# Experts of a two-layer model: 31 blocks of 256 rows and nine plain float32 tiles of 128 rows in place of 39 blocks

## The chip, the cores and the metric

The kernel runs on one core of one Trainium2 chip. The metric is the device time of one execution in microseconds (us); lower is better.

## The reference

Two layers act in sequence on x of shape (4, 1024, 256), each step with a residual and a layer norm: causal linear attention with decay, a mixture of experts, sparse attention that keeps 32 scores per row, and a feed-forward network in blockwise FP4. The change concerns the experts:

```python
probs = softmax(x @ gate_w.T)                  # 4096 tokens, 8 experts
w, idx = top_k(probs, 2); w = w / sum(w)       # each token goes to two experts
for each expert (gup, dn, ce):
    g, u = split(x @ gup.T, 2)                 # gup 2048 x 256
    acc += ce[:, None] * (silu(g) * u @ dn.T)  # dn 256 x 1024
```

## The kernel before

The stages run one behind the other, each in a block of its own (linear attention, experts, combine, sparse attention, FP4 network). While the linear attention runs, GpSimd scatters every token's row into `dispatch` in DRAM, each of the eight experts with a region of its own. At the end of that stage `BlockPlan` (L206) cuts the regions into blocks of 256 rows: on VectorE it counts the blocks of each expert, and for each of 39 blocks finds the first row (`blk_row`) and the expert (`blk_weight`), then turns `slot_of` (where each token's output will lie) from region rows to block rows (L286 to L292). SyncE fills the tail behind each region with 256 rows of zeros (L298). 39 is the most that 8,192 assignments over eight experts can need; all 39 are always computed.

`stage_experts` (L1026) computes one block as follows. SyncE loads the block's rows (`xs`, 256 KB, L1086) and its expert's weights (`up_raw` in two halves of 1 MB, L1094; `down_raw`, 1 MB, L1098). Products in float32 are made of three passes: every operand is cut into a rounded part (`_hi`, type fp32r) and the rest (`_lo`), and TensorE forms hi*hi, hi*lo and lo*hi. ScalarE makes `up_hi` and `down_hi` (L1177, L1195), GpSimd `up_lo` and `down_lo` (L1327, L1334); ScalarE and VectorE cut the turned rows (L1184, L1236) and the hidden values (L1190, L1242). On TensorE, `up` (L1121) runs over four groups, each of two 128-wide tiles m: twelve matmuls into a gate bank (128 weights by 256 rows each, L1136 to L1139), twelve into an up bank. ScalarE takes tanh of the gate bank (L1203), VectorE forms silu and the product (L1289, L1294). Then TensorE turns the next block's rows (four transposes, L1117), and `down` (L1143) makes 48 matmuls of 256 columns (L1154 to L1158). ScalarE copies the result out and stores it (L1215, L1220). The weights of block i+1 are loaded and cut while block i is computed.

VectorE also rounds the FP4 network's weights in the first 36 blocks: three matrices (k), four pieces each, nine steps per piece, three steps behind each block (`round_fp4`, L1246; `some`, L1302).

## Time and profile before

| | us |
|---|---|
| median of three runs | 2058.48 |
| lowest and highest of them | 2057.01 and 2063.15 |
| the profiled execution, its own time | 2059.27 |
| span of its trace | 2057.4 |
| granted TensorE clock, mean share of full speed | 0.964 |

The trace covers the profiled execution but for 1.87 us around it. PE is TensorE's matmuls and PEld its weight loads, DVE is VectorE, ACT ScalarE, POOL GpSimd, SP SyncE. A matmul's row gives its start and a modelled duration; since matmuls are pipelined, the pace of a stream is the distance between starts, not the duration. Experts take the stretch from 544 to 1282 us.

### The profile page before, as it was taken

How to read it: one execution, taken by the hardware profiler on the slowest of the kernel's cores; microseconds unless marked ns; L12 is line 12 of the kernel's file. 1: busy time of each engine (PE TensorE's matmuls, PEld its weight loads, DVE VectorE, ACT ScalarE, POOL GpSimd, SP SyncE). 2: the span in 40 equal slices, each digit the busy share in tenths (PEclk: the TensorE clock that was granted, in tenths of full speed). 3: DMA queues.
4: the chain of work that ended last, by engine and by line, in shares of the span. 5: the costliest groups of instructions: out<-in, count | busy, mean ns of one | idle time of the engine just before them, and what ended most of it. 6: DMA issues, size and time to landing. Idle time of an engine off the chain costs nothing. (4 is left out here: it accounts for less than half of the span.)

```text
span 2057.4 us, 33918 instructions
## 1 busy us (share of the span) xinstructions
PE 1826.3 (89%) x11480; PEld 1537.6 (75%) x11480; DVE 1429.9 (70%) x3030; ACT 879.9 (43%) x1425; POOL 1228.4 (60%) x860
## 2 busy tenths in 40 slices
PE   5999999998389999999999998588888885799997
PEld 4778877777389999999999998465555554566665
DVE  4677666766356666666666664577999995688885
ACT  4232233231155666656666664233444433344443
POOL 2335444454567778777778775761444443488886
PEclk9999999999599999999999999799999997899999
DMA  2001101000656665565655663320000000000000
GB/s 87 11 21 42 42 31 32 32 22 34 194 209 207 201 208 194 194 209 194 214 192 194 206 198 113 96 72 0 0 1 1 1 0 0 0 11 21 10 21 21
DMA packets 58901, 181.83 MB, mean 88 GB/s; under 512 B 6471, under 2 KB 36167, under 8 KB 43847
## 3 DMA queue, kind: packets, MB, share of 16 engines
q1 hardware_dynamic: 42070, 153.84, 22.5%
q0 software_dynamic: 6144, 16.79, 2.6%
q10 hardware_dynamic: 10608, 10.23, 1.4%
q8 instruction: 41, 0.67, 0.1%
q14 instruction: 38, 0.30, 0.0%
HBM read 155.66 MB, written 25.17 MB: 88 GB/s over the span
## 5 line engine op out<-in xcount | busy, mean ns | idle before, releaser
L1327 POOL TENSOR_TENSOR up_lo<-up_raw,up_hi 128x1024 fp32r<-128x1024 f32 x156 | 373.7, 2408 | 52.7 <-ACT up_hi L1177 51.0
L1334 POOL TENSOR_TENSOR down_lo<-down_raw,down_hi 128x2048 fp32r<-128x2048 f32 x39 | 180.9, 4639 | 126.8 <-ACT down_hi L1195 126.8
L1289 DVE SCALAR_TENSOR_TENSOR silu<-tanh,gate_ps 128x512 f32<-128x512 f32 x156 | 107.3, 688 | 204.7 <-ACT tanh L1203 204.7
L1136 PE MATMUL up_ps<-x_hi,up_hi 128*128 128x256 f32 x624 | 185.6, 297 | 9.4 <-DVE h_lo L1242 7.2
L1136 PE MATMUL gate_ps<-x_hi,up_hi 128*128 128x256 f32 x624 | 177.4, 284 | 6.4 <-issue 6.4
L1177 ACT CAST up_hi<-up_raw 128x1024 fp32r<-128x1024 f32 x156 | 165.1, 1059 | 40.4 <-DMA up_raw<-in_gupT 40.4
L1154 PE MATMUL y_ps<-down_hi,h_hi 128*128 128x256 f32 x624 | 180.4, 289 | 0.0
L1139 PE MATMUL up_ps<-x_hi,up_lo 128*128 128x256 f32 x624 | 177.3, 284 | 0.0
L1138 PE MATMUL up_ps<-x_lo,up_hi 128*128 128x256 f32 x624 | 177.2, 284 | 0.0
L1138 PE MATMUL gate_ps<-x_lo,up_hi 128*128 128x256 f32 x624 | 177.2, 284 | 0.0
L1156 PE MATMUL y_ps<-down_lo,h_hi 128*128 128x256 f32 x624 | 177.0, 284 | 0.0
L1158 PE MATMUL y_ps<-down_hi,h_lo 128*128 128x256 f32 x624 | 177.0, 284 | 0.0
L1139 PE MATMUL gate_ps<-x_hi,up_lo 128*128 128x256 f32 x624 | 176.8, 283 | 0.0
L1203 ACT ACTIVATE tanh<-gate_ps 128x512 f32<-128x512 f32 x156 | 93.5, 599 | 143.0 <-PE gate_ps L1139 143.0
L1294 DVE SCALAR_TENSOR_TENSOR up_ps<-silu,up_ps 128x512 f32<-128x512 f32 x156 | 108.5, 696 | 48.9 <-PE up_ps L1139 46.4
L1136 PEld LDWEIGHTS up_ps<-x_hi,up_hi 128*128 128x128 f32 x624 | 119.8, 192 | 24.6 <-DVE h_lo L1242 23.1
L1658 PE MATMUL out_ps<-v,keptT 128*128 128x256 f32 x512 | 127.3, 405 | 8.9 <-ACT keptT L1603 8.9
L1136 PEld LDWEIGHTS gate_ps<-x_hi,up_hi 128*128 128x128 f32 x624 | 120.5, 193 | 6.8 <-issue 6.8
L1658 PEld LDWEIGHTS out_ps<-v,keptT 128*128 128x128 f32 x512 | 101.3, 203 | 30.1 <-issue 16.0
L1138 PEld LDWEIGHTS gate_ps<-x_lo,up_hi 128*128 128x128 f32 x624 | 120.5, 193 | 0.0
L1139 PEld LDWEIGHTS gate_ps<-x_hi,up_lo 128*128 128x128 f32 x624 | 120.5, 193 | 0.0
L1154 PEld LDWEIGHTS y_ps<-down_hi,h_hi 128*128 128x128 f32 x624 | 120.3, 193 | 0.1
(328 smaller groups left out, 5263.5 us busy)
## 6 DMA issues: line engine op xcount, KB each, us to landing
up_raw<-in_gupT SPq DMA_DIRECT2D x78, 1024.0 KB, 5.4
down_raw<-in_downT SPq DMA_DIRECT2D x39, 1024.0 KB, 4.8
xs<-dispatch SPq DMA_DIRECT2D x39, 256.0 KB, 2.7
expert_out<-y_out ACTq DMA_DIRECT2D x39, 256.0 KB, 4.8
xT<-in_xT SPq DMA_DIRECT2D x8, 512.0 KB, 3.4
xin<-in_x SPq DMA_DIRECT2D x8, 512.0 KB, 3.8
out<-rows SPq DMA_DIRECT2D x8, 512.0 KB, 2.9
dispatch<-zero_rows SPq DMA_DIRECT2D x9, 256.0 KB, 2.0
```

The lines of the kernel that those rows point to most:

```text
L1136: nc.tensor.matmul(out, up_hi[:, m, cols], x_hi[:, d, :], start=(d == 0), stop=False)
L1138: nc.tensor.matmul(out, up_hi[:, m, cols], x_lo[:, d, :], start=False, stop=False)
L1139: mm = nc.tensor.matmul(out, up_lo[:, m, cols], x_hi[:, d, :], start=False, stop=(d == KD - 1))
L1154: nc.tensor.matmul(out, h_hi[:, m, cols], down_hi[:, m, :], start=(m == 0), stop=False)
L1156: nc.tensor.matmul(out, h_hi[:, m, cols], down_lo[:, m, :], start=False, stop=False)
L1158: mm = nc.tensor.matmul(out, h_lo[:, m, cols], down_hi[:, m, :], start=False, stop=(m == NMF - 1))
L1177: nc.scalar.copy(up_hi[:, n * G:(n + 1) * G, :], up_raw[:, n * G * PIECE:(n + 1) * G * PIECE].rearrange("p (m n) -> p m n", m=G)).then_inc ...
L1289: nc.vector.scalar_tensor_tensor(out=silu[:, n % 2, :], in0=tanh[:, n % 2, :], scalar=1.0, in1=gate_ps[n % 2][:, :], op0=ALU.add, op1=ALU. ...
L1294: nc.vector.scalar_tensor_tensor(out=up_ps[n % 2][:, :], in0=silu[:, n % 2, :], scalar=0.5, in1=up_ps[n % 2][:, :], op0=ALU.mult, op1=ALU. ...
L1327: nc.gpsimd.tensor_tensor(up_lo[:, tiles, :], up_raw[:, n * G * PIECE:(n + 1) * G * PIECE].rearrange("p (m n) -> p m n", m=G), up_hi[:, ti ...
L1334: nc.gpsimd.tensor_tensor(down_lo[:, :, :], down_raw[:, :].rearrange("p (m n) -> p m n", m=NMF), down_hi[:, :, :].bitcast(F32), ALU.subtra ...
L1658: mm = nc.tensor.matmul(out_ps[:, :], keptT[:, n, :], g.v[:, n * B + t % B, :], start=(n == 0), stop=(n == NC - 1))
```

## The change

The rows of the experts are now cut into 31 blocks of two 128-row tiles and nine single tiles. `BlockPlan` counts tiles: each expert takes as many whole pairs as it has, and a tile left over, or one beyond the 31st pair, goes to a single. The blocks run as before. The nine singles come behind them, unrolled, in plain float32: no operand is cut, and every matmul is one call on float32 tiles. A single's up phase has two halves, each with eight matmuls into a gate bank and eight into an up bank (128 weights by 128 rows); its down phase has eight matmuls (128 rows as weights, 256 columns). The weights of the singles rotate through three whole buffers. The second and third buffers, the turned rows and the hidden values lie where the `_hi` and `_lo` tiles of the blocks were. The last step of the plan (`slot_of`) moves to the head of VectorE's program in the experts (`find_rows`, ten operations). The zero tail is 128 rows. The third matrix of the FP4 rounding is spread over six of the last seven blocks and the first six singles. The diff, cut to its core:

```diff
-NBLK = (2 * B * SEQ + NE * (BLK - 1)) // BLK
+NSUB = (2 * B * SEQ + NE * (P - 1)) // P
+NS = NE + (NSUB - NE) % 2
+NBLK = (NSUB - NS) // 2
+NSLOT = NBLK + NS
...
+        issued(nc.vector.tensor_tensor(self.needed[:, :, :], g.count[:, :].unsqueeze(2).to_broadcast([P, NE, NT]),
+                                       g.tile_at[:, :].unsqueeze(1).to_broadcast([P, NE, NT]), ALU.is_gt))
...
-        is_expert = self.is_expert
-        chained(nc.vector.tensor_tensor(is_expert[:, :, :],
...
-        chained(nc.vector.tensor_reduce(self.moved[:, :], is_expert[:, :, :], AX.X, ALU.add))
-        chained(nc.vector.tensor_tensor(g.slot_of[:, :], g.slot_of[:, :], self.moved[:, :], ALU.subtract))
...
-            sp.dma_start(g.dispatch[bass.ds(r, BLK), :].rearrange("(p r) d -> p (r d)", p=P),
-                         g.zero_rows[:, :]).then_inc(self.zeroed, 16)
+            sp.dma_start(g.dispatch[bass.ds(r, P), :], g.zero_rows[:, 0:DM]).then_inc(self.zeroed, 16)
...
-        up_hi, up_lo = sb("up_hi", [P, NMF, PIECE], F32R), sb("up_lo", [P, NMF, PIECE], F32R)
-        down_hi, down_lo = sb("down_hi", [P, NMF, DM], F32R), sb("down_lo", [P, NMF, DM], F32R)
+        with ExitStack() as halves:
+            def half(name, shape):
+                return halves.enter_context(nc.sbuf_tensor(name, shape, F32R))
+            up_hi, up_lo = half("up_hi", [P, NMF, PIECE]), half("up_lo", [P, NMF, PIECE])
+            down_hi, down_lo = half("down_hi", [P, NMF, DM]), half("down_lo", [P, NMF, DM])
+            x_hi, h_hi = half("x_hi", [P, KD, BLK]), half("h_hi", [P, NMF, BLK])
+        up_one, up_two = sb("up_one", [P, NMF * PIECE]), sb("up_two", [P, NMF * PIECE])
+        down_one, down_two = sb("down_one", [P, NMF * DM]), sb("down_two", [P, NMF * DM])
+        x_single, h_single = sb("x_single", [P, 2, KD, P]), sb("h_single", [P, 2, NMF, P])
         xs = sb("xs", [P, TB, DM])
-        x_hi, x_lo = sb("x_hi", [P, KD, BLK], F32R), sb("x_lo", [P, KD, BLK], F32R)
+        x_lo, h_lo = sb("x_lo", [P, KD, BLK], F32R), sb("h_lo", [P, NMF, BLK], F32R)
...
+        xT1 = [x_single[:, s, :, :] for s in range(2)]
+        h1 = [h_single[:, s, :, :] for s in range(2)]
...
+        TURNS, GROUPS, OUTS, LOADS = NBLK * 2, NBLK * NG, NBLK * TB, NBLK * 16
...
+                def load_single(s):
+                    k = s % 3
+                    row = sp.value_load(g.blk_row[0:1, NBLK + s:NBLK + s + 1], min_val=0, max_val=NE * STR)
+                    sp.wait_ge(turned, TURNS + max(s * 2 - 2, 0))
+                    sp.dma_start(xs[:, s % 2, :], g.dispatch[bass.ds(row, P), :]).then_inc(xs1_in[s % 2], 16)
+                    weight = sp.value_load(g.blk_weight[0:1, NBLK + s:NBLK + s + 1], min_val=0, max_val=(NE - 1) * P)
+                    for half in range(2):
+                        if s == 0:
+                            sp.wait_ge(up_lo_done, GROUPS - NG + (half + 1) * NG // 2)
+                        elif s < 3:
+                            sp.wait_ge(up_full, GROUPS - NG + (half + 1) * NG // 2)
+                        else:
+                            sp.wait_ge(up_full, GROUPS + s * 2 - 6 + half + 1)
+                        tiles, cols = slice(half * HALF_M, (half + 1) * HALF_M), HALF_M * PIECE
+                        sp.dma_start(ups[k][:, tiles, :],
+                                     g.gupT[bass.ds(weight, P), half * cols:(half + 1) * cols].rearrange(
+                                         "p (m n) -> p m n", m=HALF_M)).then_inc(up1_in[k][half], 16)
+                    if s == 0:
+                        sp.wait_ge(down_lo_done, NBLK)
+                    else:
+                        sp.wait_ge(y_full, OUTS + max(s - 2, 0))
+                    sp.dma_start(downs[k], g.downT[bass.ds(weight, P), :].rearrange("p (m n) -> p m n", m=NMF)
+                                 ).then_inc(down1_in[k], 16)
+                for s in range(NS):
+                    load_single(s)
...
+                def turn_single(s):
+                    pe.wait_ge(xs1_in[s % 2], (0 if s % 2 else LOADS) + s // 2 * 16 + 16)
+                    if s:
+                        pe.wait_ge(x1_kept, s * 2)
+                    else:
+                        pe.wait_ge(x_lo_done, TURNS)
+                    for d in range(KD):
+                        nc.tensor.transpose(turn_ps[d][:, 0:P], xs[:, s % 2, d * P:(d + 1) * P],
+                                            g.ident[:, :]).then_inc(turned, 1)
+                def up_single(s):
+                    pe.wait_ge(x1_kept, s * 2 + 2)
+                    for half in range(2):
+                        if s % 3 == 0:
+                            pe.wait_ge(up1_in[0][half], LOADS + s // 3 * 16 + 16)
+                        elif half == 0:
+                            pe.wait_ge(up1_in[s % 3][half], s // 3 * 32 + 32)
+                        for k, (ps, full) in enumerate(((gate_ps, gate_full), (up_ps, up_full))):
+                            if k == 0:
+                                pe.wait_ge(gate_free, GROUPS + 2 + (s * 2 - 2 + half + 1 if s else 0))
+                            elif s:
+                                pe.wait_ge(h1_done, s * 2 - 2 + half + 1)
+                            else:
+                                pe.wait_ge(h_lo_done, GROUPS)
+                            for j in range(HALF_M):
+                                m = half * HALF_M + j
+                                for d in range(KD):
+                                    mm = nc.tensor.matmul(ps[half][:, j * P:(j + 1) * P],
+                                                          ups[s % 3][:, m, (d * 2 + k) * P:(d * 2 + k + 1) * P],
+                                                          xT1[s % 2][:, d, :], start=(d == 0), stop=(d == KD - 1))
+                            mm.then_inc(full, 1)
+                def down_single(s):
+                    pe.wait_ge(down1_in[s % 3], (0 if s % 3 else LOADS) + s // 3 * 16 + 16)
+                    pe.wait_ge(y_free, OUTS + max(s - 1, 0))
+                    for m in range(NMF):
+                        if m % HALF_M == 0:
+                            pe.wait_ge(h1_done, s * 2 + m // HALF_M + 1)
+                        mm = nc.tensor.matmul(y_ps[s % 2][:, 0:DM], h1[s % 2][:, m, :], downs[s % 3][:, m, :],
+                                              start=(m == 0), stop=(m == NMF - 1))
+                    mm.then_inc(y_full, 1)
                 def one(i, more, first=False):
                     up(i, first)
                     if more:
                         turn(i + 1)
+                    else:
+                        turn_single(0)
                     down(i)
                 turn(0)
                 blocks(pe, one)
+                for s in range(NS):
+                    up_single(s)
+                    if s + 1 < NS:
+                        turn_single(s + 1)
+                    down_single(s)
...
+                def keep_x(s):
+                    act.wait_ge(up_full, GROUPS + max(s * 2 - 2, 0))
+                    for d in range(KD):
+                        act.wait_ge(turned, TURNS + s * 2 + d + 1)
+                        nc.scalar.copy(xT1[s % 2][:, d, :], turn_ps[d][:, 0:P]).then_inc(x1_kept, 1)
+                def single(s):
+                    for half in range(2):
+                        act.wait_ge(gate_full, GROUPS + s * 2 + half + 1)
+                        act.wait_ge(gate_free, GROUPS + 2 + (s * 2 - 2 + half + 1 if s else 0))
+                        nc.scalar.activation(tanh[:, half, :], gate_ps[half][:, :], ACT.Tanh,
+                                             scale=0.5).then_inc(tanh_done, 1)
+                    if s + 1 < NS:
+                        keep_x(s + 1)
+                    act.wait_ge(stored, LOADS)
+                    if s >= 2:
+                        act.wait_ge(stored1[s % 2], (0 if s % 2 else LOADS) + s // 2 * 16)
+                    act.wait_ge(y_full, OUTS + s + 1)
+                    nc.scalar.copy(y_out[:, s % 2, :], y_ps[s % 2][:, 0:DM]).then_inc(y_free, 1)
+                    act.wait_ge(y_free, OUTS + s + 1)
+                    row = NBLK * BLK + s * P
+                    act.dma_start(g.expert_out[row:row + P, :], y_out[:, s % 2, :]).then_inc(stored1[s % 2], 16)
...
+                    else:
+                        keep_x(0)
...
+                def thirds(k, piece, third):
+                    for part in range(third * ROUND // 3, (third + 1) * ROUND // 3):
+                        round_fp4(k, piece, part)
...
+                def single(s):
+                    for half in range(2):
+                        dve.wait_ge(tanh_done, GROUPS + s * 2 + half + 1)
+                        if s:
+                            dve.wait_ge(h1_done, s * 2 - 2 + half + 1)
+                        nc.vector.scalar_tensor_tensor(out=silu[:, half, :], in0=tanh[:, half, :], scalar=1.0,
+                                                       in1=gate_ps[half][:, :], op0=ALU.add,
+                                                       op1=ALU.mult).then_inc(gate_free, 1)
+                        dve.wait_ge(up_full, GROUPS + s * 2 + half + 1)
+                        dve.wait_ge(gate_free, GROUPS + 2 + s * 2 + half + 1)
+                        dve.wait_ge(y_full, OUTS + max(s - 1, 0))
+                        nc.vector.scalar_tensor_tensor(out=h1[s % 2][:, half * HALF_M:(half + 1) * HALF_M, :],
+                                                       in0=by_tile(silu[:, half, :]), scalar=0.5,
+                                                       in1=by_tile(up_ps[half][:, :]), op0=ALU.mult,
+                                                       op1=ALU.mult).then_inc(h1_done, 1)
...
+                    is_expert, of_expert = (a[:, 0:2 * NT * NE].rearrange("p (a e) -> p a e", e=NE) for a in (wa, wm))
+                    chained(nc.vector.tensor_tensor(is_expert, g.expert_of[:, :].unsqueeze(2).to_broadcast([P, 2 * NT, NE]),
+                                                    g.iota8[:, :].unsqueeze(1).to_broadcast([P, 2 * NT, NE]),
+                                                    ALU.is_equal))
+                    for k, table in enumerate((g.held_rows, g.single_move, g.pair_shift)):
+                        chained(nc.vector.tensor_tensor(of_expert, is_expert,
+                                                        table[:, :].unsqueeze(1).to_broadcast([P, 2 * NT, NE]), ALU.mult))
+                        chained(nc.vector.tensor_reduce(moved[:, k, :], of_expert, AX.X, ALU.add))
+                    chained(nc.vector.tensor_tensor(moved[:, 0, :], g.slot_of[:, :], moved[:, 0, :], ALU.is_ge))
+                    chained(nc.vector.tensor_tensor(moved[:, 1, :], moved[:, 1, :], moved[:, 0, :], ALU.mult))
+                    chained(nc.vector.tensor_tensor(moved[:, 2, :], moved[:, 2, :], moved[:, 1, :], ALU.add))
+                    chained(nc.vector.tensor_tensor(g.slot_of[:, :], g.slot_of[:, :], moved[:, 2, :], ALU.subtract))
                 nc.vector.memset(silu[:, :, :], 0.0).then_inc(gate_free, 2)
...
+                find_rows()
                 rest_x(0)
                 some(0, 0)
                 with dve.Fori(1, PARTS) as piece:
                     some(0, piece)
-                for k in range(1, 3):
-                    with dve.Fori(0, PARTS) as piece:
-                        some(k, piece)
-                for i in range(9 * PARTS, NBLK - 1):
-                    one(i, True)
-                one(NBLK - 1, False)
+                with dve.Fori(0, PARTS) as piece:
+                    some(1, piece)
+                for i in range(6 * PARTS, NBLK):
+                    one(i, i < NBLK - 1)
+                    if i < 6 * PARTS + 6:
+                        thirds(2, (i - 6 * PARTS) // 3, i % 3)
+                for s in range(NS):
+                    single(s)
+                    if s < 6:
+                        thirds(2, 2 + s // 3, s % 3)
```

## Rows read from the trace of the kernel before

**Rows 1.** The page's first part: busy us, share of the span and instructions, whole execution.
```profile
PE 1826.3 (89%) x11480; PEld 1537.6 (75%) x11480; DVE 1429.9 (70%) x3030; ACT 879.9 (43%) x1425; POOL 1228.4 (60%) x860
```

**Rows 2.** Stretches: length, busy us per engine (instructions), granted clock, DMA share, GB/s.
```profile
582.00:1242.00 660.00, 657.84 (x5350) 643.57 (x5349) 417.31 (x612) 402.98 (x612) 510.82 (x181) 1.00 0.60 201
```

**Rows 3.** Timeline of TensorE: start us, duration us; two neighbours, then four blocks' first matmuls.
```profile
910.28 0.28 PE L1154 MATMUL y_ps<-down_hi,h_hi 128*128 128x256 f32 x1
910.40 0.28 PE L1156 MATMUL y_ps<-down_lo,h_hi 128*128 128x256 f32 x1
...
1206.78 0.28 PE L1136 MATMUL gate_ps<-x_hi,up_hi 128*128 128x256 f32 x1
...
1225.05 0.28 PE L1136 MATMUL gate_ps<-x_hi,up_hi 128*128 128x256 f32 x1
...
1243.16 0.28 PE L1136 MATMUL gate_ps<-x_hi,up_hi 128*128 128x256 f32 x1
...
1261.26 0.28 PE L1136 MATMUL gate_ps<-x_hi,up_hi 128*128 128x256 f32 x1
```

**Rows 4.** Timeline of SyncE's queue: the row loads of two blocks.
```profile
598.18 0.39 SPq L1086 DMA_DIRECT2D xs<-dispatch  x1
...
908.82 0.39 SPq L1086 DMA_DIRECT2D xs<-dispatch  x1
```

**Rows 5.** Timeline of TensorE in the linear attention: plain float32 matmuls.
```profile
302.58 0.44 PE L570 MATMUL av<-state,q_dec 128*128 128x130 f32 x2
302.86 0.56 PE L575 MATMUL av<-vaug,probs 128*128 128x65 f32 x4
303.25 0.67 PE L588 MATMUL st<-vaug,k_dec 128*128 128x130 f32 x4
303.67 0.48 PE L452 MATMUL pj<-wv_hi,xT_hi 128*128 128x512 f32 x1
...
336.73 7.07 PE L492 MATMUL pj<-woT,yT 128*128 128x256 f32 x32
343.74 0.49 PE L550 MATMUL sc<-qk 64*128 64x128 f32 x4
```

**Rows 6.** Weight loads: their timeline beside rows 5, then one group of them.
```profile
302.52 0.30 PEld L570 LDWEIGHTS av<-state,q_dec 128*128 128x128 f32 x2
302.75 0.53 PEld L575 LDWEIGHTS av<-vaug,probs 128*128 128x128 f32 x4
303.19 0.53 PEld L588 LDWEIGHTS st<-vaug,k_dec 128*128 128x128 f32 x4
303.65 0.19 PEld L452 LDWEIGHTS pj<-wv_hi,xT_hi 128*128 128x128 f32 x1
...
L588 PEld LDWEIGHTS st<-vaug,k_dec 128*128 128x128 f32 x256 | 33.8, 192 | 0.0
```

**Rows 7.** Timeline of TensorE: a block's transposes between its up and down phases.
```profile
907.93 0.28 PE L1139 MATMUL up_ps<-x_hi,up_lo 128*128 128x256 f32 x1
908.05 0.60 PE L1117 MATMUL turn_ps<-ident,xs 128*128 128x128 f32 x4
908.40 0.36 PE L1154 MATMUL y_ps<-down_hi,h_hi 128*128 128x256 f32 x1
```

**Rows 8.** Groups of VectorE, ScalarE: xcount, busy us, mean ns, idle us before.
```profile
L1294 DVE SCALAR_TENSOR_TENSOR up_ps<-silu,up_ps 128x512 f32<-128x512 f32 x156 | 108.5, 696 | 48.9 <-PE up_ps L1139 46.4
L1276 DVE TENSOR_TENSOR wa<-wa,wm 128x352 f32<-128x352 f32 x4 | 8.8, 2193 | 0.0
L1203 ACT ACTIVATE tanh<-gate_ps 128x512 f32<-128x512 f32 x156 | 93.5, 599 | 143.0 <-PE gate_ps L1139 143.0
L1215 ACT COPY y_out<-y_ps 128x256 f32<-128x256 f32 x78 | 29.1, 373 | 117.1 <-PE y_ps L1158 117.1
```

**Rows 9.** DMA issues: KB each, median us from issue to landing.
```profile
up_raw<-in_gupT SPq DMA_DIRECT2D x78, 1024.0 KB, 5.4
down_raw<-in_downT SPq DMA_DIRECT2D x39, 1024.0 KB, 4.8
xs<-dispatch SPq DMA_DIRECT2D x39, 256.0 KB, 2.7
```

**Rows 10.** Stretches as in rows 2: the busiest ones of the DMA.
```profile
545.00:570.00 25.00, 14.11 (x88) 13.39 (x88) 4.25 (x8) 7.97 (x10) 13.96 (x5) 0.69 0.95 291
905.00:907.00 2.00, 1.97 (x17) 1.77 (x16) 1.29 (x2) 0.85 (x2) 1.96 (x2) 1.00 0.93 393
```

**Rows 11.** Timeline around the first block: end of the plan, VectorE's first work, TensorE's.
```profile
534.24 0.69 DVE L291 TENSOR_REDUCE moved<-expu 128x64 f32<-128x512 f32 x1
534.96 0.23 DVE L292 TENSOR_TENSOR slot_of<-slot_of,moved 128x64 f32<-128x64 f32 x1
544.23 0.91 DVE L1310 MEMSET silu<- 128x1024 f32 x1 [9.04 <-PEq L429]
552.68 0.76 DVE L1236 TENSOR_TENSOR x_lo<-turn_ps,x_hi 128x256 fp32r<-128x256 f32 x2 [7.54 <-ACT x_hi L1184]
554.90 0.55 PE L1136 MATMUL gate_ps<-x_hi,up_hi 128*128 128x256 f32 x1 [6.40 <-issue]
```

**Rows 12.** Stretches as in rows 2: TensorE idle, then at work again.
```profile
567.90:575.10 7.20, 0.00 (x0) 0.00 (x0) 1.99 (x4) 3.67 (x6) 2.55 (x2) 0.70 0.84 348
575.20:580.50 5.30, 5.30 (x25) 5.30 (x26) 2.46 (x4) 2.78 (x5) 4.42 (x3) 0.50 0.07 13
```

More of the change, by code:

```diff
@@ L244, in chained, with over, number @@
             op.then_inc(self.step, 1)
+        def chained(op):
+            issued(op)
             dve.wait_ge(self.step, n)
+        def over(a, blocks):
+            return a.unsqueeze(1).to_broadcast([P, blocks, NE])
+        def number(lo, hi):
+            return g.blk_no[:, lo:hi].unsqueeze(2).to_broadcast([P, hi - lo, NE])
+        issued(nc.vector.tensor_tensor(self.needed[:, :, :], g.count[:, :].unsqueeze(2).to_broadcast([P, NE, NT]),
+                                       g.tile_at[:, :].unsqueeze(1).to_broadcast([P, NE, NT]), ALU.is_gt))
@@ L262, in on_vector @@
             last, reach = ends, 2 * reach
-        ends = last
-        chained(nc.vector.tensor_tensor(starts[:, :], ends, blocks[:, :], ALU.subtract))
-        chained(nc.vector.scalar_tensor_tensor(out=shift[:, :], in0=starts[:, :], scalar=-float(BLK),
-                                               in1=g.region[:, :], op0=ALU.mult, op1=ALU.add))
-        number = g.blk_no[:, :].unsqueeze(2).to_broadcast([P, NBLK, NE])
-        chained(nc.vector.tensor_tensor(past[:, :, :], number, over_blocks(ends), ALU.is_ge))
@@ L291, in on_vector @@
[L291 to L292 removed]
+        chained(nc.vector.tensor_tensor(edge[:, 0, :, :], edge[:, 1, :, :], parts[:, :, :], ALU.subtract))
+        issued(nc.vector.tensor_scalar(held[:, :, :], edge[:, :, 0, :], float(NBLK), None, ALU.min))
+        issued(nc.vector.tensor_tensor(past[:, 0:NBLK, :], number(0, NBLK), over(edge[:, 1, 0, :], NBLK), ALU.is_ge))
@@ new lines, in on_vector @@
+        chained(nc.vector.tensor_tensor(mine[:, 0:NBLK, :], number(0, NBLK), over(edge[:, 0, 0, :], NBLK), ALU.is_ge))
+        issued(nc.vector.scalar_tensor_tensor(out=single[:, :, :], in0=held[:, :, :], scalar=-2.0,
+                                              in1=edge[:, :, 1, :], op0=ALU.mult, op1=ALU.add))
+        chained(nc.vector.tensor_tensor(placed[:, :], held[:, 1, :], held[:, 0, :], ALU.subtract))
+        issued(nc.vector.tensor_tensor(past[:, NBLK:NSLOT, :], number(NBLK, NSLOT), over(single[:, 1, :], NS),
+                                       ALU.is_ge))
@@ new lines, in on_vector @@
+        issued(nc.vector.tensor_tensor(mine[:, NBLK:NSLOT, :], number(NBLK, NSLOT), over(single[:, 0, :], NS),
+                                       ALU.is_ge))
+        issued(nc.vector.scalar_tensor_tensor(out=g.held_rows[:, :], in0=placed[:, :], scalar=float(BLK),
+                                              in1=g.region[:, :], op0=ALU.mult, op1=ALU.add))
+        chained(nc.vector.scalar_tensor_tensor(out=g.pair_shift[:, :], in0=edge[:, 0, 0, :], scalar=-float(BLK),
+                                               in1=g.region[:, :], op0=ALU.mult, op1=ALU.add))
@@ new lines, in on_vector @@
+        issued(nc.vector.tensor_reduce(used[:, :], mine[:, :, :], AX.X, ALU.add))
+        issued(nc.vector.scalar_tensor_tensor(out=g.single_move[:, :], in0=one_shift[:, :], scalar=-float(NBLK * BLK),
+                                              in1=g.pair_shift[:, :], op0=ALU.add, op1=ALU.subtract))
+        issued(nc.vector.tensor_tensor(past[:, 0:NBLK, :], mine[:, 0:NBLK, :], over(g.pair_shift[:, :], NBLK),
+                                       ALU.mult))
+        chained(nc.vector.tensor_tensor(past[:, NBLK:NSLOT, :], mine[:, NBLK:NSLOT, :], over(one_shift[:, :], NS),
+                                        ALU.mult))
@@ L294, in on_sync @@
+        nc.vector.tensor_copy(g.blk_weight[:, :], owner[:, :])
+        issued(nc.vector.tensor_tensor(used[:, :], g.blk_base[:, :], used[:, :], ALU.mult))
+        chained(nc.vector.tensor_reduce(row[:, :], past[:, :, :], AX.X, ALU.add))
+        chained(nc.vector.tensor_tensor(row[:, :], row[:, :], used[:, :], ALU.add))
+        nc.vector.tensor_scalar(g.blk_row[:, :], row[:, :], float(NE * STR), None, ALU.add)
     def on_sync(self, sp, g):
@@ L1305, in some @@
                         one((k * PARTS + piece) * 3 + third, True)
-                        for part in range(third * ROUND // 3, (third + 1) * ROUND // 3):
-                            round_fp4(k, piece, part)
+                        thirds(k, piece, third)
+                def single(s):
[13 more added lines that the diff above has]
+                                                       op1=ALU.mult).then_inc(h1_done, 1)
```

122 lines of the change are left out of this document (67 added, 55 removed).

## The prediction

> **What bounds the kernel now.** The page's first part comes first: TensorE is the busiest engine at 89% of the span [rows 1], but that is a mean over five stages with different limits. So the stretch of the experts is read by itself: from 582 to 1242 us TensorE is busy for 657.84 of 660 us at full granted clock, its weight loads for 643.57, GpSimd for 510.82, and the DMA for 0.60 of the time [rows 2]. No other resource is near its limit, so a block costs what its matmuls cost. The timeline gives their pace: neighbours start 0.12 us apart, so the 144 matmuls of a block take 17.3 us, and whole blocks repeat every 18.27 us (1206.78 to 1225.05), or every 18.11 (1225.05 to 1243.16, then to 1261.26) once the FP4 rounding is over [rows 3]. The first value holds all along: the row loads at 598.18 and 908.82 are 17 blocks apart, 18.27 each [rows 4].
>
> **What is removed.** 39 blocks become 31. Before, 36 blocks carry rounding and three don't; after, 30 (24 for two matrices and six for the third) and one. So six blocks of 18.27 and two of 18.11 go: 145.8 us, all of it on the path, because TensorE has no gaps there.
>
> **What is added.** Nine single tiles, each with 32 plain float32 matmuls of 128 columns, eight of 256 columns, and two transposes.
>
> Plain float32 is not used in the experts today, but it is in the linear attention. There each matmul of the code appears as two instructions with a weight load each. The eight matmuls of 256 columns are priced by L492: 32 instructions from 336.73 to 343.74, which is 0.219 each [rows 5], so 8 x 2 x 0.219 = 3.50 us.
>
> The trace has no 128-column matmul with full weights in plain float32; the nearest is 130 columns. Four of these from 303.25 to 303.67 make 0.105 each; the ten instructions from 302.58, six of 130 columns and four of 65, make 0.109 [rows 5]. The weight loads of the same ten keep an even beat, 302.52 to 303.65, or 0.113 [rows 6]. I take 0.112, near that beat, because a single has a new load for every instruction as these have; the ends kept for the range are 0.105 and the 0.12 of the three-pass matmuls. 32 x 2 x 0.112 = 7.17 us, between 6.72 and 7.68.
>
> Four transposes start at 908.05 and the down phase behind them at 908.40, 0.09 each [rows 7]; two are 0.18. For the changes from up to transposes to down I add 0.1 (0 to 0.3). A single tile: 7.17 + 3.50 + 0.28 = 10.95 us, between 10.40 and 11.6. Nine: 98.6, between 93.6 and 104.4.
>
> **What lies beside it.** The other engines have little to do in a single. ScalarE has two tanh of 0.60, and three copies of at most 0.37 each, going by the y copy [rows 8]. VectorE has four operations of 0.70, and in six singles three rounding steps, each at most the 2.19 of the longest [rows 8]: at most 9.4 of 10.95 us. Were that cover gone, a tile would last as long as its VectorE work. The one hand-over inside a tile is the second half of the hidden values: they are ready 0.70 after the up phase, while TensorE still has two transposes and four down matmuls, 1.93 us. GpSimd has nothing left to do there. SyncE issues four transfers a tile, about 0.4 each [rows 4].
>
> The waits that SyncE's queue gains (a weight half waits for the up half of three tiles earlier, the down weights for a down phase two tiles earlier) hold back only later loads behind them on that queue. A load issued so is needed some 29 us later, and 1 MB lands 4.8 to 5.4 us after issue [rows 9]. The first tile's weights load in the last block, and most of the second's; the second's down weights and all of the third's are issued when that block ends, and the second tile needs its down weights 18 us after that.
>
> `find_rows` puts ten operations before VectorE's first subtraction: like the four that leave the plan, large ones cost 0.69 and small ones 0.23 [rows 11], so 7 x 0.72 + 4 x 0.25 less one small = 5.8 us with the gaps. They begin after the memset at 545.1 and end by 551; the subtraction comes at 552.68, after ScalarE, so the load of the first weights hides them. Without that cover, 5.8 us is the price; I take nothing. The plan's shorter end brings nothing either: VectorE was done at 535.2 and the stage went on to 544 [rows 11]. The zero tails are half as large; the scatter beside them may land a little sooner, so 0 to 1 us gained; I take 0.
>
> **The sum.** -145.8 + 98.6 = -47.2. The profiled execution took 2059.27 us, of which 2057.4 are its span and 1.87 lie around it: 2012.1. That execution stands 0.8 above the median of the runs shown, so 2011.3 is the number to compare with 2058.5. With the ends of the tile, 2006 to 2017; with the two ends of the stage, 2005 to 2019.
>
> **Rival 1: the loads set the pace.** A block moves 3.67 MB in 18.27 us, a single 3.41 MB (3 MB of weights in 1024 KB pieces, rows and result) in 10.95, which is 311 GB/s against a mean of 201 now [rows 2]. What speaks for it is that the first 25 us of the experts, with the DMA 0.95 busy, moved only 291 GB/s; against it, 393 GB/s at 0.93 busy when one weight transfer ran alone [rows 10]. And two tiles lie loaded or under way in advance. From the end of the last block to the last tile's down phase 25.3 MB must land within 8 x 10.95 + 7.35 = 95 us, so TensorE begins to wait only below 266 GB/s. At 230 the last load comes at 110 us, 15 late: 2026. At the present mean of 201 it comes at 126, 31 late: 2042. I give it 0.12.
>
> **Rival 2: the weight load shows.** One weight load lasts 192 ns but they come every 0.113 us [rows 6], so they overlap. If with 128 columns and full weights they did not, each of the 64 instructions would take 0.192: 5.1 us more a tile, 46 in all, and the time would be 2057, no change. Half of that excess gives 2034. The ten instructions of rows 5, in the same format and of this size, speak against it: 0.05, of which 0.02 falls within no change. The Trainium skill ("TensorE: Matmul & The Clock Gate", section "Back-to-back issue gap") gives a sustained pace of about 81 ns for pairs of a weight load and a matmul of 128 columns; with the four passes that "FP8 and Floating Point Precision", section "Matmul Precision", counts for true FP32, an estimate from both is 0.32 us a matmul, and the sum would be about 2041. By that rule the pace per instruction would be 0.16, and the trace has 0.11 for 130 columns, so it disagrees; its chance lies within the 0.05.
>
> **Rival 3: slower, through the clock.** In the first block TensorE waited 7.2 us for weights; the granted clock fell, and the next 25 matmuls took 0.21 us each at 0.50, which is 1.2 GHz, instead of 0.12 [rows 12], 1.77 times as long. If every single waited for its loads and then ran so, a tile would cost 19.4 us and nine 174.5, 28.7 more than the blocks removed: 2087. It decides from a tile of 16.2 us, that is when about 0.62 of the singles' work runs at the low clock. Its place is the start of each up phase, and it needs loads far later than rival 1 has them: 0.04.
>
> That the change doesn't do what it says is hardly open: the counts are constants of the program, and all 31 blocks and nine singles are computed whatever the routing is.
>
> **How the numbers follow.** The forecast, TensorE-bound singles, has 0.79 and rivals 0.12, 0.05 and 0.04. The range goes from 2005 to 2027: the forecast's own ends, with the ends of its unknown costs, and rival 1 down to 230 GB/s. Outside are the slower loads and rivals 2 and 3. A measurement of this kernel can tell about 0.3%, 6.2 us, from no change. Faster by more than that: the forecast, rival 1 and most of rival 2, 0.94; within it 0.02; slower 0.04.
>
> **What would show it.** Right: in the profile after, TensorE's starts in the singles 0.11 apart in the up phase and 0.22 in the down phase, first matmuls of singles 10.9 us apart, the clock at 1.00 through them, the experts' stretch 47 us shorter and the other stages as long as before. Rival 1 would show as waits for `up_one`, `up_two` or `down` loads on TensorE, growing from the third tile on; rival 2 as starts near 0.19 without any wait; rival 3 as 0.50 in the granted clock behind such waits. A first subtraction later than 552.7 would show that `find_rows` is not covered. The forecast is wrong if a tile takes over 11.6 us.

## The result and the profile after

The changed kernel took 2011.16 us (median of four runs, 2010.64 to 2011.77) against 2060.28 (2057.01 to 2063.15) for the kernel before, measured beside it: a ratio of 0.976, 95% interval 0.9745 to 0.9779. The prediction was 2011.3, faster. The profiled execution took 2010.75 us, its span is 2009.0, at a granted clock of 0.961.

The page's first part after, to set beside [rows 1]:

```profile
PE 1777.5 (88%) x11034; PEld 1489.5 (74%) x11034; DVE 1379.8 (69%) x2968; ACT 807.8 (40%) x1334; POOL 1114.9 (55%) x824
```

TensorE is the busiest engine still, with 48.8 us less. Stretches after, with the columns of [rows 2]: the first block and part of the second, the other blocks, the nine singles, and all that follows the experts.

```profile
543.40:582.00 38.60, 20.15 (x122) 19.43 (x123) 15.62 (x28) 14.90 (x21) 21.65 (x9) 0.65 0.75 238
582.00:1132.90 550.90, 549.48 (x4472) 538.23 (x4471) 349.94 (x509) 331.88 (x507) 417.22 (x147) 1.00 0.61 204
1132.90:1230.40 97.50, 97.26 (x737) 93.21 (x736) 31.77 (x54) 17.69 (x44) 0.00 (x0) 1.00 0.68 261
1232.60:2009.00 776.40, 646.77 (x2668) 448.94 (x2668) 628.67 (x1395) 286.52 (x483) 440.00 (x442) 0.94 0.06 18
```

In the singles TensorE is busy for 97.26 of 97.50 us at full clock, GpSimd does nothing, and VectorE a third of the time. TensorE's timeline, from the first single to the start of the second, tells the pace:

```profile
1132.85 1.95 PE L1267 MATMUL gate_ps<-x_single,up_raw 128*128 128x128 f32 x16
1134.64 1.95 PE L1267 MATMUL up_ps<-x_single,up_raw 128*128 128x128 f32 x16
1136.42 1.95 PE L1267 MATMUL gate_ps<-x_single,up_raw 128*128 128x128 f32 x16
1138.21 1.95 PE L1267 MATMUL up_ps<-x_single,up_raw 128*128 128x128 f32 x16
1140.00 0.38 PE L1247 MATMUL turn_ps<-ident,xs 128*128 128x128 f32 x2
1140.22 3.62 PE L1278 MATMUL y_ps<-down_raw,h_single 128*128 128x256 f32 x16
1143.67 1.95 PE L1267 MATMUL gate_ps<-x_single,up_one 128*128 128x128 f32 x16
```

From start to start, 64 instructions of the up phase take 7.15 us (0.112 each), the transposes 0.22, the 16 of the down phase 3.45 (0.216 each): 10.82 us. All nine singles have this length. TensorE's waits in the whole of the experts (columns: us in total, times, longest) are three, all ahead of the singles:

```profile
PE turn_ps L1194 <- DMA xs<-dispatch: 24.1, 1, 24.1
PE up_ps L1213 <- DVE h_lo L1396: 8.8, 1, 8.8
PE gate_ps L1213 <- issue: 6.4, 1, 6.4
```

At the start, VectorE's timeline has `find_rows` between the memset and the first subtraction [rows 11]:

```profile
543.55 0.91 DVE L1506 MEMSET silu<- 128x1024 f32 x1 [11.40 <-PEq L453]
544.38 0.63 DVE L1494 TENSOR_TENSOR wa<-expert_of,iota 128x512 f32<-128x512 f32 x1
...
550.16 0.23 DVE L1504 TENSOR_TENSOR slot_of<-slot_of,moved 128x64 f32<-128x64 f32 x1
552.06 0.75 DVE L1390 TENSOR_TENSOR x_lo<-turn_ps,x_hi 128x256 fp32r<-128x256 f32 x2 [1.67 <-ACT x_hi L1310]
```

It took 6.0 us, and VectorE then still waited 1.67 us for ScalarE.

### The profile page after: what moved, and what is told of

Same layout as the page of the kernel before. It is cut to its first block and busy times, and to the rows that moved or that the text cites. A ratio compares the mean times of both kernels' runs of the same rounds, so it can differ in the third digit from the quotient of the medians.

```text
span 2009.0 us, 32444 instructions
## 1 busy us (share of the span) xinstructions
PE 1777.5 (88%) x11034; PEld 1489.5 (74%) x11034; DVE 1379.8 (69%) x2968; ACT 807.8 (40%) x1334; POOL 1114.9 (55%) x824
## 5 line engine op out<-in xcount | busy, mean ns | idle before, releaser
L1529 POOL TENSOR_TENSOR up_lo<-up_raw,up_hi 128x1024 fp32r<-128x1024 f32 x124 | 296.8, 2406 | 47.7 <-ACT up_hi L1303 46.6
L1536 POOL TENSOR_TENSOR down_lo<-down_raw,down_hi 128x2048 fp32r<-128x2048 f32 x31 | 143.6, 4634 | 99.7 <-ACT down_hi L1321 99.7
L1213 PE MATMUL up_ps<-x_hi,up_hi 128*128 128x256 f32 x496 | 147.9, 298 | 10.2 <-DVE h_lo L1396 8.8
L1213 PE MATMUL gate_ps<-x_hi,up_hi 128*128 128x256 f32 x496 | 141.2, 285 | 6.4 <-issue 6.4
L1231 PE MATMUL y_ps<-down_hi,h_hi 128*128 128x256 f32 x496 | 143.2, 289 | 0.0
L1235 PE MATMUL y_ps<-down_hi,h_lo 128*128 128x256 f32 x496 | 140.5, 283 | 0.0
L1233 PE MATMUL y_ps<-down_lo,h_hi 128*128 128x256 f32 x496 | 140.5, 283 | 0.0
L1891 DVE MATCH_REPLACE8 scores_left<-best,scores_left 128x1024 f32<-128x1024 f32 x96 | 115.6, 1204 | 0.0
L1842 PE MATMUL score_ps<-k,q 128*128 128x512 f32 x256 | 114.5, 592 | 1.1 <-PEq L1586 1.1
L1885 DVE MAX8 best<-scores_left 128x8 f32<-128x1024 f32 x96 | 113.2, 1205 | 0.0
```

Source lines behind the costliest of these rows:

```text
L1213: nc.tensor.matmul(out, up_hi[:, m, cols], x_hi[:, d, :], start=(d == 0), stop=False)
L1231: nc.tensor.matmul(out, h_hi[:, m, cols], down_hi[:, m, :], start=(m == 0), stop=False)
L1233: nc.tensor.matmul(out, h_hi[:, m, cols], down_lo[:, m, :], start=False, stop=False)
L1235: mm = nc.tensor.matmul(out, h_lo[:, m, cols], down_hi[:, m, :], start=False, stop=(m == NMF - 1))
L1529: nc.gpsimd.tensor_tensor(up_lo[:, tiles, :], up_raw[:, n * G * PIECE:(n + 1) * G * PIECE].rearrange("p (m n) -> p m n", m=G), up_hi[:, ti ...
L1536: nc.gpsimd.tensor_tensor(down_lo[:, :, :], down_raw[:, :].rearrange("p (m n) -> p m n", m=NMF), down_hi[:, :, :].bitcast(F32), ALU.subtra ...
```

## The experiments

All start from the changed kernel. "Experts" is the time from SyncE's first row load to the start of ScalarE's last copy of a result, in the profiled execution; the stages behind it take 777.0 to 779.2 us in the runs listed with it, so differences of 1 to 2 us are read from this column. The kernel before took 2057.74 us beside the runs timed once, 2060.84 beside the last two of the table, and 2060.06 beside the other runs timed four or five times.

| | time, us | runs | experts, us |
|---|---|---|---|
| before, beside the changed kernel | 2060.28 | 4 | 734.65 |
| after | 2011.16 | 4 | 686.28 |
| one buffer | 2013.61 | 1 | 689.04 |
| two buffers | 2011.93 | 4 | 686.74 |
| half of the products | 1985.01 | 1 | |
| three passes | 2036.28 | 1 | |
| rows twice | 2008.52 | 1 | 684.69 |
| late FP4 loads | 2000.40 | 5 | 674.96 |
| ... and half the rounding in singles | 1999.48 | 5 | 675.73 |
| VectorE written out | 1996.18 | 5 | 670.07 |
| ... and rest first | 1982.26 | 5 | 657.70 |

**Do the loads set the pace? One buffer, two buffers.** The main lines of the edit for one buffer (for two it has 2, 4 and 1 where this has 1, 2 and 0):

```diff
-                    k = s % 3
+                    k = s % 1
...
-                            sp.wait_ge(up_full, GROUPS + s * 2 - 6 + half + 1)
+                            sp.wait_ge(up_full, GROUPS + s * 2 - 2 + half + 1)
...
-                        sp.wait_ge(y_full, OUTS + max(s - 2, 0))
+                        sp.wait_ge(y_full, OUTS + max(s - 0, 0))
...
```

> The nine singles share one weight buffer in place of three, so every load waits until TensorE has read the piece that it overwrites. Theory (TensorE sets the pace, the loads have room): the three loads of a tile are issued some 3.6 us apart, each is needed about 7.2 us after its issue, and 1 MB lands in 4.8 to 5.4 us when it runs alone; so a tile still starts every 10.8 us, or at most 1 us later, and the time is 2011 to 2020 us. Rival (the loads set the pace and the three buffers hide it): at 230 to 311 GB/s 1 MB takes 3.4 to 4.6 us beside two other loads and lands behind its need; a tile takes 12.5 to 15 us, 15 to 38 us more in all (2026 to 2049), with waits for up_raw and down_raw on TensorE in every tile and a granted clock below 1.00 behind them.

With one buffer, seven of the eight distances between tiles were still 10.82 us; two stops were left. TensorE's timeline has them (idle time and what ended it in brackets):

```profile
1194.75 0.44 PE L1247 MATMUL turn_ps<-ident,xs 128*128 128x128 f32 x2 [1.10 <-DMA xs<-dispatch]
...
1228.83 3.72 PE L1278 MATMUL y_ps<-down_raw,h_single 128*128 128x256 f32 x16 [1.40 <-DMA down_raw<-in_downT]
```

Together 2.5 us. The stops are a little longer than the 1 us that the theory allowed a tile, but they come in two tiles only; the rival's waits in every tile, 15 to 38 us, did not come.

> The nine singles rotate through two weight buffers in place of three. With one buffer two waits of 1.1 and 1.4 us were left. Theory (the loads have room): with two, every load has a whole tile of 10.8 us more, so no wait is left, tiles start every 10.82 us and the time is that of three buffers, 2011 +- 1 us. Rival (only three keep TensorE fed): waits for weights in the third and later tiles, 2013 us or more.

Two buffers left no wait and the time of three (ratio to the kernel before 0.9765, 0.975 to 0.9779). The third buffer buys nothing here.

**Where would they? Half of the products.**

```diff
-                                for d in range(KD):
+                                for d in range(1):
...
-                    for m in range(NMF):
+                    for m in range(0, NMF, 2):
...
```

> Half of the matmuls of the singles are left out (one of the two halves of the model width in the up phase, every second hidden tile in the down phase); all loads stay. This shows where the loads begin to set the pace. TensorE alone would need 3.57 + 1.73 + 0.2 = 5.5 us a tile. Theory (the DMA moves about 420 GB/s when several loads are under way): 3.41 MB take 8.1 us, so tiles settle at about 8.1 us with waits for weights, and the time is 1978 to 1990 us. Rival (the loads were near their limit at 311 GB/s already): tiles stay at 10.9 us and the time stays at 2011 us. If the waits lower the clock to 0.50, the half tile takes about 9.7 us on TensorE and sets the pace itself: about 2000 us.

From the third single's start (1146.49) to the ninth's (1195.71) six tiles took 8.2 us each on average. The stretches (columns as before), that whole time and one tile behind a wait, then TensorE's start of that tile and of one behind another wait:

```profile
1146.49:1195.71 49.22, 38.57 (x253) 34.41 (x253) 21.49 (x36) 12.01 (x30) 0.00 (x0) 0.93 1.02 418
...
1162.90:1169.40 6.50, 6.50 (x32) 6.50 (x33) 1.76 (x3) 1.20 (x2) 0.00 (x0) 0.53 1.02 415
```

```profile
1162.89 2.05 PE L1267 MATMUL gate_ps<-x_single,up_one 128*128 128x128 f32 x8 [3.15 <-issue]
...
1187.57 1.13 PE L1267 MATMUL gate_ps<-x_single,up_one 128*128 128x128 f32 x8 [3.05 <-issue]
```

So the DMA gives 418 GB/s when loads queue up, and below 8.2 us a tile would be bound by it; the real tile, at 10.82, is 24% away. Behind the 3.15 us stop the granted clock was 0.53: the mechanism of the prediction's third rival exists, but it needs loads that are late. It does not come with every stop: behind the one of 3.05 us the clock stayed at 1.00, and the same eight instructions took 1.13 us for 2.05. What decides between the two is not shown.

**Is it the format or the tile? Three passes.**

```diff
-                                    mm = nc.tensor.matmul(ps[half][:, j * P:(j + 1) * P],
-                                                          ups[s % 3][:, m, (d * 2 + k) * P:(d * 2 + k + 1) * P],
-                                                          xT1[s % 2][:, d, :], start=(d == 0), stop=(d == KD - 1))
+                                    for q in range(3):
+                                        mm = nc.tensor.matmul(
+                                            ps[half][:, j * P:(j + 1) * P],
+                                            h_lo[:, m, d * P:(d + 1) * P],
+                                            x_lo[:, d, 0:P],
+                                            start=(d == 0 and q == 0), stop=(d == KD - 1 and q == 2))
...
```

The down phase is changed in the same way.

> The singles keep their size and loads, but each product is three fp32r matmuls, as in the blocks, in place of one plain float32 matmul (two instructions). Nothing is cut: the operands are rounded values left by the last blocks, so the singles' output is not the experts' and the cost of cutting is not in the time. It shows which part of the gain is the format and which the smaller tile. If the columns set the pace, 128 columns take half of the 0.12 us of 256: 96 x 0.06 + 24 x 0.12 + 0.28 = 8.9 us a tile, nine 80, about 1994 us. If the weight load sets it (0.112 us an instruction, the beat of plain float32 too): 96 x 0.112 + 2.9 + 0.28 = 13.9 us a tile, nine 125, 2039 us.

```profile
1133.69 2.84 PE L1268 MATMUL up_ps<-x_lo,h_lo 128*128 128x128 f32 x24
1136.37 2.84 PE L1268 MATMUL gate_ps<-x_lo,h_lo 128*128 128x128 f32 x24
...
1141.89 3.11 PE L1282 MATMUL y_ps<-h_lo 128*128 128x256 f32 x24
1144.84 1.34 PE L1268 MATMUL gate_ps<-x_lo,h_lo 128*128 128x128 f32 x11
```

This is TensorE's timeline again. 24 fp32r matmuls of 128 columns take 2.68 us, 0.112 each: the same as an instruction of plain float32 with 128 columns, and nearly as much as fp32r with 256 (2.95 over 24, 0.123). At 128 columns the columns no longer set the pace, and the second answer came true: 13.78 us a tile. So singles in the blocks' format would have brought 2057.7 - 2036.3 = 21 us at most, since the cost of cutting is not in it; plain float32, with two instructions a product for three, brought the rest, 9 x (13.78 - 10.82) = 26.6 us. What sets the 0.112 is a cost that an instruction pays at 128 columns in either format; the load of its weights is the candidate, but no run took it away. The Trainium skill ("TensorE: Matmul & The Clock Gate", section "LDWEIGHTS (loading the stationary operand)") divides the number of weight columns by 1.2, an estimate of 107 ns for 128; that agrees with 0.112, which the 81 ns of its section "Back-to-back issue gap" does not.

**Is `find_rows` covered? Rows twice.**

```diff
-                    for k, table in enumerate((g.held_rows, g.single_move, g.pair_shift)):
+                    for k, table in 2 * list(enumerate((g.held_rows, g.single_move, g.pair_shift))):
```

> The six large operations behind the first in find_rows run twice on VectorE, 4.3 us more ahead of its first subtraction. Theory: TensorE's first matmul of the experts waits for GpSimd's first difference at 554.1 us, so about 1.5 us of the 4.3 is still covered beyond the 1.67 that VectorE waits today; the first matmul comes 1 to 1.5 us later, and the 8.75 us wait of TensorE for the second block's weights takes that up, since it ends with a load: the time stays at 2011 +- 1 us. Rival (nothing takes it up): the time is 1.2 to 2.7 us longer.

Both expectations missed the size of the delay, and the sign of the outcome. GpSimd's first four subtractions in one row, then VectorE's timeline from its last large operation on, with the same four small operations that took 0.22 or 0.23 us each after:

```profile
553.20 9.75 POOL L1529 TENSOR_TENSOR up_lo<-up_raw,up_hi 128x1024 fp32r<-128x1024 f32 x4 [16.53 <-ACT up_hi L1303]
...
553.88 0.69 DVE L1500 TENSOR_REDUCE moved<-wm 128x64 f32<-128x512 f32 x1
554.60 1.54 DVE L1501 TENSOR_TENSOR moved<-slot_of,moved 128x64 f32<-128x64 f32 x1
556.17 2.27 DVE L1502 TENSOR_TENSOR moved<-moved 128x64 f32<-128x64 f32 x1
558.48 2.26 DVE L1503 TENSOR_TENSOR moved<-moved 128x64 f32<-128x64 f32 x1
560.77 2.27 DVE L1504 TENSOR_TENSOR slot_of<-slot_of,moved 128x64 f32<-128x64 f32 x1
563.07 0.75 DVE L1390 TENSOR_TENSOR x_lo<-turn_ps,x_hi 128x256 fp32r<-128x256 f32 x2
```

From 553.20 on GpSimd subtracts, 2.4 us an operation, and all but the first of the small operations, which have two inputs in SBUF, now last about as long as one of those. The reduction at 553.88, with one input, took 0.69 beside GpSimd as it does alone. The Trainium skill ("SBUF — State Buffer", section "Who interferes with whom") says that a VectorE operation with two SBUF inputs contends with a GpSimd operation that reads SBUF, and one with a single input does not; the trace agrees, 2.27 us for 0.23 and 0.69 for 0.69. TensorE's first matmul came 9.7 us later (8.8, counted from the first row load), and still the experts were 1.6 us shorter. Its starts with idle time say why:

```profile
563.88 0.58 PE L1213 MATMUL gate_ps<-x_hi,up_hi 128*128 128x256 f32 x1 [14.97 <-DVE x_lo L1390]
577.81 0.39 PE L1213 MATMUL up_ps<-x_hi,up_hi 128*128 128x256 f32 x1 [1.60 <-DVE h_lo L1396]
```

The 8.8 us wait inside the first block shrank to 1.60: the second block's weights come when they come, so a delay ahead of that wait is taken out of it. Of the 1.6 us, 1.05 are there at the last result of the first block. The stretches of this run (columns as before) add the clock: half at the first restart, but full behind the short wait, where it was half behind the long one of the kernel before [rows 12].

```profile
554.00:564.00 10.00, 0.12 (x1) 0.12 (x1) 9.65 (x7) 4.45 (x4) 10.00 (x5) 0.50 0.96 228
564.00:568.00 4.00, 4.00 (x19) 4.00 (x20) 0.53 (x1) 0.60 (x1) 3.47 (x1) 0.50 1.05 267
...
576.00:580.00 4.00, 2.40 (x20) 2.20 (x20) 2.69 (x5) 2.98 (x5) 4.00 (x3) 1.00 0.06 25
```

**What makes that wait? Late FP4 loads.**

```diff
                 load(0, True)
+                load(1, False)
...
                     sp.dma_start(dst, src).then_inc(fp4_in[k], 16)
-                with sp.Fori(1, NBLK) as i:
+                    load(k + 2, False)
+                with sp.Fori(5, NBLK) as i:
...
```

> The three loads of FP4 weights, which stand between the first and the second block's loads on SyncE's queue, move behind the loads of the second, third and fourth block, one each; the rounding starts three blocks later and its last three steps lie in the ninth single. Theory: ScalarE's wait of 9.88 us for the second block's weights is due to those loads, and TensorE's 8.75 us wait and the 25 matmuls at half clock behind it (0.09 us more each, 2.3 us) follow from it; all go but for about 1 us, and three rounding steps more lie in singles (0.5 us): 2011 - 10 to 11.5 = 1999.5 to 2001 us. Rival (the second block's weights are late anyway, since they wait for GpSimd's differences, and the FP4 loads get in the way of a later block): 2005 to 2011 us, with a new wait on TensorE in the second to fifth block.

The time is 2000.4 us (ratio to before 0.9711, 0.9698 to 0.9724), the experts 11.3 us shorter than after: the theory's number. TensorE's starts with idle time, where 0.45 us are left of 8.75:

```profile
555.62 0.55 PE L1215 MATMUL gate_ps<-x_hi,up_hi 128*128 128x256 f32 x1 [6.75 <-issue]
567.91 0.39 PE L1215 MATMUL up_ps<-x_hi,up_hi 128*128 128x256 f32 x1 [0.45 <-DVE h_lo L1398]
```

**What does the rounding cost? Half of it in the singles, and VectorE written out.**

> As the run with late FP4 loads, and half of the FP4 rounding (18 of 36 groups of three steps) lies in the singles, two groups in each, in place of six groups. A block with rounding takes 18.27 us, one without 18.11, and singles show no cost. Theory: nine blocks fewer than in that run carry rounding, 9 x 0.16 = 1.4 us less than it. Rival (six steps of rounding in a single delay the hidden values that TensorE waits for): singles longer than 10.82 us with waits for h_single, the time the same as there or longer.

No gain: 1999.48 us, interval of the ratio 0.9696 to 0.9723, the same as without. The rival did not come either: the singles keep their 10.82 us, with no wait on TensorE. The pace of the blocks shows that the 0.17 us is not the rounding's. SyncE's row loads of that run; VectorE forms the blocks of the first two intervals here in a loop without rounding, of the next three written out with rounding, of the last in a loop with rounding:

```profile
733.36 0.39 SPq L1136 DMA_DIRECT2D xs<-dispatch  x1
751.65 0.39 SPq L1136 DMA_DIRECT2D xs<-dispatch  x1
769.93 0.39 SPq L1136 DMA_DIRECT2D xs<-dispatch  x1
788.03 0.39 SPq L1136 DMA_DIRECT2D xs<-dispatch  x1
806.13 0.39 SPq L1136 DMA_DIRECT2D xs<-dispatch  x1
824.24 0.39 SPq L1136 DMA_DIRECT2D xs<-dispatch  x1
842.52 0.39 SPq L1136 DMA_DIRECT2D xs<-dispatch  x1
```

18.29 and 18.28 in a loop, 18.10 to 18.11 written out, 18.28 in a loop. This run has 26 blocks in loops and the one before 21, which takes back 5 x 0.17 = 0.9 us; the experts are 0.8 us longer. The next run writes all of VectorE's blocks out:

```diff
...
-                with dve.Fori(1, PARTS) as piece:
-                    some(0, piece)
...
+                for i in range(NBLK):
+                    one(i, i < NBLK - 1)
+                    if 3 <= i < 30:
+                        thirds((i - 3) // 12, (i - 3) % 12 // 3, i % 3)
...
```

> The run with late FP4 loads, and VectorE's blocks are written out one by one, so that its waits are for constants and not for values of a loop counter; the work and its order are the same. In the runs so far a block took 18.29 us where VectorE's part stood in a loop, with FP4 rounding or without, and 18.12 where it was written out, with rounding or without. Theory (VectorE starts later after a wait whose value comes from the loop, and TensorE waits for its rest of the hidden values twice a block): all blocks take 18.12, so 21 blocks gain 0.17 us, 3.6 us in all: 2000.4 - 3.6 = 1996.8. Rival (the rounding costs the 0.17): blocks 4 to 30 with rounding stay at 18.29 and the time at 2000 us.

1996.18 us (ratio 0.9688, 0.9675 to 0.9701), and every block behind the second at 18.10 to 18.13, 27 of the 31 with rounding. Where the 0.17 arises is seen on TensorE's timeline after, first a block in the loop, then one written out:

```profile
903.52 0.28 PE L1216 MATMUL gate_ps<-x_hi,up_lo 128*128 128x256 f32 x1
903.83 0.39 PE L1213 MATMUL up_ps<-x_hi,up_hi 128*128 128x256 f32 x1
904.05 0.28 PE L1215 MATMUL up_ps<-x_lo,up_hi 128*128 128x256 f32 x1
...
1031.44 0.28 PE L1216 MATMUL gate_ps<-x_hi,up_lo 128*128 128x256 f32 x1
1031.67 0.39 PE L1213 MATMUL up_ps<-x_hi,up_hi 128*128 128x256 f32 x1
1031.89 0.28 PE L1215 MATMUL up_ps<-x_lo,up_hi 128*128 128x256 f32 x1
```

Starts are 0.12 apart elsewhere; here 0.31 and 0.22, or 0.23 and 0.22, twice a block. TensorE waits there for the rest of the hidden values of the group before last, and VectorE hands it over 0.08 later in the loop. A block's own code differs there only in its waits, which are for values of a counter; that these are the cause, and not something else in a loop, no run shows by itself. No such wait stands in the view of waits, and TensorE's busy share hides it, because modelled matmul ends reach over the next start; its weight loads show some of it, with 643.57 of 660 us [rows 2].

**Can the stop itself go? Rest first.** VectorE forms that rest before it waits for the next up matmuls:

```diff
...
+                        if n:
+                            rest_h(i, n - 1)
+                        if n < NG:
                             dve.wait_ge(up_full, i * NG + n + 1)
...
-                        if n:
-                            rest_h(i, n - 1)
...
```

> The run with VectorE's blocks written out, and in each block VectorE forms the rest of the hidden values of group n-1 before it waits for group n's up matmuls, not behind the product of group n. TensorE stands still twice a block for that rest (starts 0.23 and 0.22 us apart where neighbours are 0.12). Theory: both stops go, 2 x 0.21 = 0.42 us a block, 31 blocks 13 us: about 1984 us, blocks of 17.7 us. Rival (the product of group n comes later now and TensorE waits for that instead, or GpSimd's 14.3 us of differences and ScalarE's copies hold the pace): blocks stay at 18.1 us or get longer, 1997 us or more.

1982.26 us (ratio 0.9623, 0.961 to 0.9636), blocks of 17.71 us. Two of SyncE's row loads, then the stretch of the blocks, columns as before: 4331 matmuls in 518 us are 0.12 each, TensorE and its weight loads are without a gap, and GpSimd is busy for four fifths.

```profile
869.19 0.39 SPq L1136 DMA_DIRECT2D xs<-dispatch  x1
886.90 0.39 SPq L1136 DMA_DIRECT2D xs<-dispatch  x1
...
582.00:1100.00 518.00, 518.00 (x4331) 518.00 (x4330) 328.61 (x493) 324.77 (x494) 410.42 (x145) 1.00 0.64 211
```

This version is 79 us faster than the kernel before, measured beside it, and about 29 faster than the changed one. It holds three edits beyond the change: late FP4 loads, VectorE written out, rest first.

## Why the prediction was right, and where it was off

- **What bounds it: right.** TensorE sets the pace of the singles; they have no wait, and one buffer less moves nothing. It sets that of the blocks too, but for the stops told below.
- **The tile: right, a little too dear.** 10.82 us against 10.95, within 10.40 to 11.6: the up phase 7.15 (7.17 forecast), the down phase 3.45 (3.50), transposes and changes 0.22 (0.28). Nine tiles: 1.2 us less than forecast.
- **The removed blocks: the size nearly right, the cause wrong.** The prediction read 18.27 and 18.11 us as blocks with and without FP4 rounding. Runs with rounding in written-out blocks (18.11) and without it in loops (18.28) show that VectorE's loop makes the difference. Twelve looped blocks go and four written-out ones come in their place: 12 x 18.28 - 4 x 18.11 = 146.9 us, where 145.8 was forecast. The two paces are only 0.17 us apart, so the wrong split could not miss by much.
- **"TensorE has no gaps there": wrong.** Two stops a block, 18.29 - 17.71 = 0.58 us together, lay in the looped blocks, and 18.11 - 17.71 = 0.40 in those written out, though TensorE counts as busy for 657.84 of 660 us there [rows 2]. It did no harm to the sum, since whole block times were subtracted. With 21 blocks in loops and ten written out it hid 21 x 0.58 + 10 x 0.40 = 16 us; from the run with late FP4 loads to the last one the experts became 17.3 us shorter.
- **`find_rows` at nothing: right.** 6.0 us, all hidden. The prediction counts ten operations and takes one small one off its sum of 5.8; there are eleven, seven large and four small, and the eleventh is the difference. But the price named for a lost cover, 5.8 us, was wrong twice: beside GpSimd small operations took ten times as long, and in this place even a first matmul 8.8 us later cost nothing, because the wait for the second block's weights lies behind it.
- **The plan and the zero tails: nothing, as taken.** The first row load came at 544.00 us after and at 544.67 before; the runs with the same plan have it between 543.45 and 545.04, so no gain can be read from it.
- **The sum.** The span became 48.4 us shorter, 47.2 forecast. The stretch from the last result of the first block to that of the last block became 146.5 us shorter (145.8 forecast), the singles behind that added 97.2 (98.6), and the hand-over to the next stage takes 2.54 us for 3.00. On the other side, the first block's last result came 0.2 us later, and the later stages took 1.1 us more; with the hand-over they vary by 2.2 from run to run. That the medians agree to 0.2 us (2011.16 for 2011.3) is partly luck: the kernel before stood at 2058.48 in the forecast and at 2060.28 beside the result, so the medians lie 49.1 apart.
- **Rival 1** fell: waits would need less than 266 GB/s, and the DMA gave 418. Of the two reasons against it, the rate held; the tiles loaded in advance were hardly needed, since one buffer cost 2.5 us. The 291 of the first 25 us [rows 10], which spoke for it, were measured while FP4 loads were under way; the run with rows twice has 228 in such a stretch. **Rival 2** fell with 0.112 us an instruction. **Rival 3** showed its mechanism in singles only where products were left out, and not behind every stop.

## What to carry to other kernels

Price a new stage from instructions of the same format and tile in another stage of the same trace, by the distance of starts; here that was right to about 1%. Look for what differs between two paces before naming a cause: loop and rounding changed at the same block here, and only runs that parted them told. A full busy share doesn't mean that a stream is without stops: look for starts that are further apart than their neighbours, and for the in-order engine that hands over late.

## What was not expected of the hardware

- VectorE's small operations with two SBUF inputs: 0.23 us alone, 2.27 beside GpSimd's subtractions; a reduction with one input kept its 0.69.
- VectorE hands over about 0.08 us later in a loop than in blocks written out: 0.17 us a block, about 4 us in all. Its waits for a loop counter's value are the likely cause.
- Fp32r with 128 columns costs 0.112 us, hardly less than with 256 (0.12): a narrower tile saves hardly anything in that format.
- Several 1 MB loads under way together moved 418 GB/s, while 1 MB in 4.8 us from issue to landing [rows 9] is 218.
